# A macaron RWKV block on one core: late weight split cut in six pieces, and the engines' instruction orders rewritten

## The edit

The six pieces get a load semaphore each, and ScalarE's rounding of them and GpSimd's subtraction are put between other work, piece by piece. The first ScalarE piece now stands before the first pipelined chunk, the last one after `sigmoid_exp(0)`. The orders of the flat passes and of the steady pass are rewritten on all four engines; no operation is added or dropped. Cut to its core, with the parts of the flat passes around the split:

```diff
-        l_par, l_lut, l_sq, l_late = (sem(f"l_{n}") for n in ("par", "lut", "sq", "late"))
+        l_par, l_lut, l_sq = (sem(f"l_{n}") for n in ("par", "lut", "sq"))
+        l_late = [sem(f"l_late{n}") for n in range(KC + KH // 2)]
...
             for k in range(KC):
-                sp.dma_start(raw_ck[:, k], wck[:, k]).then_inc(l_late, 16)
-            sp.dma_start(raw_cv[0], wcv[:, 0:2]).then_inc(l_late, 16)
+                sp.dma_start(raw_ck[:, k], wck[:, k]).then_inc(l_late[k], 16)
+            sp.dma_start(raw_cv[0], wcv[:, 0:2]).then_inc(l_late[KC], 16)
 
             sp.wait_ge(p1_dn, EARLY * KI)
             for k in range(1, KH // 2):
-                sp.dma_start(raw_cv[k], wcv[:, 2 * k:2 * k + 2]).then_inc(l_late, 16)
+                sp.dma_start(raw_cv[k], wcv[:, 2 * k:2 * k + 2]).then_inc(l_late[KC + k], 16)
...
@@ TensorE, the steady pass @@
                 time_mix(b, 0)
                 transposes(2, c, z12_tok, (a_xn2, c + 1))
+                time_mix(b, 1)
                 down(1, d, it)
-                time_mix(b, 1)
                 time_mix(b, 2)
-                transposes(3, f, z03_tok, (v_zl[3], f + 1))
                 ck(c, 0, it)
                 ck(c, 1, it)
                 ck(c, 2, it)
+                cr(c)
+                transposes(3, f, z03_tok, (v_zl[3], f + 1))
                 ck(c, 3, it)
-                cr(c)
-                gate_up(("C", 0), f, it)
                 cv(c, 0)
                 cv(c, 1)
+                gate_up(("C", 0), f, it)
...
@@ TensorE, the flat passes ahead of the steady ones @@
             gate_up(("A", 2), 1, -1)
             time_mix(0, 0)
+            transposes(0, 2, z03_tok, (v_zl[0], 3))
             down(0, 1, 0)
-            transposes(0, 2, z03_tok, (v_zl[0], 3))
+            time_mix(0, 1)
+            transposes(1, 1, z12_tok, (a_xn1, 2))
             gate_up(("A", 0), 2, 0)
-            time_mix(0, 1)
+            gate_up(("A", 1), 2, 0)
             time_mix(0, 2)
-            transposes(1, 1, z12_tok, (a_xn1, 2))
-            gate_up(("A", 1), 2, 0)
             gate_up(("A", 2), 2, 0)
             att_out(0)
...
-            def split_late_raws():
-                act.wait_ge(l_late, 16 * NRAW)
-                for raw, hi, _ in raws:
+            def split_late_raws(n0, n1):
+                for n in range(n0, n1):
+                    raw, hi, _ = raws[n]
+                    act.wait_ge(l_late[n], 16)
                     split_hi(hi, raw).then_inc(a_raw, 1)
 
...
@@ ScalarE, the flat passes @@
             down_hi(2)
-            normalise(0, 0, z03_tok, xs[:, EARLY + 0], [(p_t[0], 0)])
+            split_late_raws(0, 1)
             early_silu(5, 1)
-            decay()
+            z_hi(0, 0, 0)
             act.activation(warm[:], mhalf[:, 0:TT], ACT.Exp)
-            z_hi(0, 0, 0)
+            silu(("A", 0), 0, -2)
             normalise(0, 1, z03_tok, xs[:, EARLY + 1], [(p_t[0], 1)])
-            silu(("A", 0), 0, -2)
-            normalise(1, 0, z12_tok, xs[:, 0], [(p_t[2], -1)])
+            split_late_raws(1, 2)
             hidden_hi(("A", 0), 0, [(p1_dn, EARLY * KI), (p_dn[0], 0)])
             silu(("A", 1), 0, -2)
+            silu(("A", 2), 0, -2)
+            tail_lo()
             hidden_hi(("A", 1), 0, [(p1_dn, EARLY * KI), (p_dn[0], 0)])
-            silu(("A", 2), 0, -2)
+            hidden_hi(("A", 2), 0, [(p1_dn, EARLY * KI), (p_dn[0], 0)])
             z_hi(0, 1, 0)
-            tail_lo()
-            hidden_hi(("A", 2), 0, [(p1_dn, EARLY * KI), (p_dn[0], 0)])
+            split_late_raws(2, 3)
+            split_late_raws(3, 4)
+            normalise(1, 0, z12_tok, xs[:, 0], [(p_t[2], -1)])
             affine(1, 0, xn1, v_cy1, a_cy1, a_xn1, "ln1_w", "ln1_b", [(v_xm, 0)])
             normalise(0, 2, z03_tok, xs[:, EARLY + 2], [(p_t[0], 2)])
             silu(("A", 0), 1, -1)
             hidden_hi(("A", 0), 1, [(p1_dn, EARLY * KI), (p_dn[0], 1)])
             silu(("A", 1), 1, -1)
-            normalise(1, 1, z12_tok, xs[:, 1], [(p_t[2], 0)])
             hidden_hi(("A", 1), 1, [(p1_dn, EARLY * KI), (p_dn[0], 1)])
             silu(("A", 2), 1, -1)
+            split_late_raws(4, 5)
             hidden_hi(("A", 2), 1, [(p1_dn, EARLY * KI), (p_dn[0], 1)])
-            split_late_raws()
             z_hi(0, 2, 0)
+            normalise(1, 1, z12_tok, xs[:, 1], [(p_t[2], 0)])
             wkv_exps(0, 0)
+            wkv_exps(0, 1)
+            affine(1, 1, xn1, v_cy1, a_cy1, a_xn1, "ln1_w", "ln1_b", [(v_xm, 3)])
             silu(("A", 0), 2, 0)
-            wkv_exps(0, 1)
             silu(("A", 1), 2, 0)
-            affine(1, 1, xn1, v_cy1, a_cy1, a_xn1, "ln1_w", "ln1_b", [(v_xm, 3)])
             sigmoid_exp(0)
+            hidden_hi(("A", 0), 2, [(p1_dn, EARLY * KI), (p_dn[0], 2)])
+            split_late_raws(5, 6)
             silu(("A", 2), 2, 0)
-            hidden_hi(("A", 0), 2, [(p1_dn, EARLY * KI), (p_dn[0], 2)])
+            hidden_hi(("A", 1), 2, [(p1_dn, EARLY * KI), (p_dn[0], 2)])
             carry_state(1)
             act.activation(warm[:], mhalf[:, 0:TT], ACT.Exp)
-            hidden_hi(("A", 1), 2, [(p1_dn, EARLY * KI), (p_dn[0], 2)])
...
@@ VectorE, the flat passes @@
             wkv_scans(0, 0)
             wkv_scans(0, 1)
-            product(("A", 1), 2, 0)
+            stats_x1(2)
+            product(("A", 0), 2, 0)
             wkv_new(0)
+            time_dx(1)
             wkv_old(0)
-            time_dx(1)
             wkv_sum(0)
             wkv_sigmoid(0)
+            product(("A", 1), 2, 0)
             wkv_reciprocal(0, 0)
             wkv_reciprocal(0, 1)
+            zero_second()
             wkv_ratio(0)
-            product(("A", 2), 2, 0)
             tmix_whole(1, 0)
             tmix_whole(1, 1)
-            zero_second()
+            product(("A", 2), 2, 0)
...
@@ GpSimd, the flat passes @@
             rsqrt(0, 0)
+            down_lo(0)
+            split_raws(0, 1)
+            down_lo(1)
+            down_lo(2)
             rsqrt(0, 1)
-            down_lo(0)
+            rsqrt_double(0)
             rsqrt(0, 2)
-            rsqrt_double(0)
-            down_lo(1)
+            hidden_lo(("A", 0), 0)
             normed(0)
-            hidden_lo(("A", 0), 0)
-            down_lo(2)
             hidden_lo(("A", 1), 0)
+            hidden_lo(("A", 2), 0)
+            split_raws(1, 2)
+            split_raws(2, 3)
+            split_raws(3, 4)
             rsqrt_double(1)
-            hidden_lo(("A", 2), 0)
-            rsqrt(0, 3)
             hidden_lo(("A", 0), 1)
             hidden_lo(("A", 1), 1)
+            split_raws(4, 5)
+            rsqrt(0, 3)
             hidden_lo(("A", 2), 1)
-            split_raws(0, NRAW)
             denominator(0)
+            split_raws(5, 6)
             hidden_lo(("A", 0), 2)
+            hidden_lo(("A", 1), 2)
             both(0)
             rsqrt(2, 0)
-            hidden_lo(("A", 1), 2)
```

More of the change, by code:

```diff
@@ L587, in _ @@
             early_transposes(0)
+            early_transposes(1)
             early_gate_up(0, 0)
-            early_transposes(1)
             early_gate_up(0, 1)
@@ L592, in _ @@
             early_down(0, 0)
+            early_gate_up(1, 1)
             early_down(0, 1)
-            early_gate_up(1, 1)
             early_down(0, 2)
+            early_gate_up(2, 0)
             early_down(0, 3)
-            early_gate_up(2, 0)
             early_down(1, 0)
+            early_gate_up(2, 1)
             early_down(1, 1)
-            early_gate_up(2, 1)
             early_down(1, 2)
@@ L603, in _ @@
             early_down(1, 3)
+            early_gate_up(3, 1)
             early_down(2, 0)
             early_down(2, 1)
-            early_gate_up(3, 1)
             early_down(2, 2)
+            early_gate_up(4, 0)
             early_down(2, 3)
-            early_gate_up(4, 0)
             early_down(3, 0)
@@ L612, in _ @@
             early_down(3, 1)
+            early_gate_up(5, 0)
             early_down(3, 2)
-            early_gate_up(5, 0)
             early_down(3, 3)
@@ L647, in _ @@
             transposes(2, 0, z12_tok, (a_xn2, 1))
+            time_mix(1, 2)
             down(0, 2, 1)
-            time_mix(1, 2)
-            cr(0)
-            transposes(1, 2, z12_tok, (a_xn1, 3))
             ck(0, 0, 1)
             ck(0, 1, 1)
-            transposes(0, 3, z03_tok, (v_zl[0], 4))
+            transposes(1, 2, z12_tok, (a_xn1, 3))
             ck(0, 2, 1)
+            cr(0)
             ck(0, 3, 1)
             cv(0, 0)
+            transposes(0, 3, z03_tok, (v_zl[0], 4))
             cv(0, 1)
@@ L672, in _ @@
             ck(1, 1, 2)
+            transposes(1, 3, z12_tok, (a_xn1, 4))
             ck(1, 2, 2)
@@ L680, in _ @@
             gate_up(("C", 1), 0, 2)
+            att_out(2)
             cv(1, 2)
-            att_out(2)
             gate_up(("C", 2), 0, 2)
@@ L690, in _ @@
             transposes(2, 6, z12_tok, (a_xn2, 7))
+            time_mix(7, 1)
             down(1, 4, 7)
```

(260 more changed lines are left out.)

36 lines of the change are left out of this document (18 added, 18 removed).

## The computation

```python
x = x + 0.5 * ffn(layernorm(x))          # h = silu(x Wgate) * (x Wup), 688 wide; out = h Wdown
x = x + attn(layernorm(x))
x = x + 0.5 * ffn(layernorm(x))

def attn(x):
    xn = ln1(x); xk, xv, xr = mixes of xn with xn one token back
    k, v, r = xk Wk, xv Wv, sigmoid(xr Wr)
    att = wkv(time_decay, time_first, k, v)      # a scan over time
    x = x + (r * att) Wo
    xn2 = ln2(x); ck, cr = mixes of xn2 with xn2 one token back
    h = square(relu(ck Wck))                     # 1024 wide
    return x + sigmoid(cr Wcr) * (h Wcv)
```

## Baseline

| | before |
|---|---|
| median of 3 runs | 429.55 us (429.3 to 429.56) |
| the profiled execution | 429.1 us, span 427.3 us |
| TensorE busy | 381.7 us, 89% |
| VectorE busy | 323.3 us, 76% |
| ScalarE busy | 290.0 us, 68% |
| GpSimd busy | 200.6 us, 47% |
| mean granted TensorE clock | 0.976 |
| reciprocals of chunk 0 on VectorE, 134.40 us on | 3.37 us |
| raw_cv loads landed | by about 92 us |

### One profiled run, no edit

How to read it: one execution, slowest core, us unless ns; L and a number is a source line. 1 busy time by engine, 2 the same in 40 slices (tenths; PEclk the granted TensorE clock), 3 DMA queues, 4 the chain that set the end, 5 groups by cost and what they waited for, 6 DMA issues and landing times. The chain is left out here.

```text
span 427.3 us, 7557 instructions
## 1 busy us (share of the span) xinstructions
PE 381.7 (89%) x2644; PEld 352.4 (82%) x2644; DVE 323.3 (76%) x586; ACT 290.0 (68%) x518; POOL 200.6 (47%) x284
## 2 busy tenths in 40 slices
PE   0259899997993999999999999999999999999986
PEld 0237688687982789999999999999999999999975
DVE  4889997643848679688889979979979988754322
ACT  5999977554799286488397487577677668455423
POOL 5400000166583545646357566575574654745513
PEclk9997999999997699999999999999999999999999
DMA  7900003020000000000000000000000000000000
GB/s 212 302 6 1 2 0 118 7 74 2 2 0 0 2 1 2 2 0 2 0 27 2 2 26 2 1 17 11 1 2 25 2 2 26 2 2 25 2 26 25
DMA packets 10245, 10.21 MB, mean 24 GB/s; under 512 B 1456, under 2 KB 8800, under 8 KB 10208
## 3 DMA queue, kind: packets, MB, share of 16 engines
q1 hardware_dynamic: 10208, 9.74, 7.3%
HBM read 7.64 MB, written 2.10 MB: 23 GB/s over the span
## 5 line engine op out<-in xcount | busy, mean ns | idle before, releaser
L1761 POOL TENSOR_TENSOR hid_lo<-hval,hid_hi 128x512 fp32r<-128x512 f32 x56 | 75.5, 1360 | 47.9 <-ACT hid_hi L733 47.9
L396 PE MATMUL gu<-z_hi,w_gu_hi 128*128 128x256 f32 (+1 forms) x264 | 68.3, 290 | 2.8 <-ACT z_hi L733 2.4
L396 PE MATMUL gu<-z_hi,w_gu_lo 128*128 128x256 f32 (+1 forms) x264 | 65.2, 279 | 0.0
L733 ACT CAST hid_hi<-hval 128x512 fp32r<-128x512 f32 x68 | 41.9, 617 | 29.1 <-DVE hval L1253 15.8
L396 PEld LDWEIGHTS gu<-z_hi,w_gu_hi 128*128 128x128 f32 (+1 forms) x264 | 49.3, 187 | 4.0 <-issue 2.8
L743 ACT ACTIVATE leaf<-bits,lutb,lutd 128x512 f32<-128x512 int32 (+1 forms) x69 | 48.2, 771 | 3.9 <-DVE bits L1154 3.2
L396 PEld LDWEIGHTS gu<-z_hi,w_gu_lo 128*128 128x128 f32 (+1 forms) x264 | 49.3, 187 | 0.3
L1724 POOL TENSOR_TENSOR veps<-mv,eps 128x2 f32<-128x2 f32 x20 | 4.0, 199 | 94.6 <-DVE mv L1229 87.6
L396 PE MATMUL gu<-z_lo,w_gu_hi 128*128 128x256 f32 (+1 forms) x264 | 44.3, 278 | 0.0
L1243 DVE TENSOR_TENSOR hval<-sil,gu 128x512 f32<-128x512 f32 x24 | 16.2, 674 | 26.9 <-ACT sil L878 24.6
L396 PEld LDWEIGHTS gu<-z_lo,w_gu_hi 128*128 128x128 f32 (+1 forms) x264 | 36.4, 187 | 0.1
(11 more groups left out here) (199 smaller groups left out, 1137.9 us busy)
## 6 DMA issues: line engine op xcount, KB each, us to landing
out<-xs SPq DMA_DIRECT2D x8, 256.0 KB, 2.1
w_sq<-in_square SPq DMA_DIRECT2D x5, 256.0 KB, 3.5
xs<-in_x SPq DMA_DIRECT2D x2, 512.0 KB, 4.9
xs<-in_x SPq DMA_DIRECT2D x4, 256.0 KB, 5.5
raw_ck<-in_wck SPq DMA_DIRECT2D x2, 512.0 KB, 4.3
raw_cv<-in_wcv SPq DMA_DIRECT2D x4, 256.0 KB, 3.5
idx_gu<-in_gate SPq DMA_DIRECT2D x5, 128.0 KB, 3.8
idx_gu<-in_up SPq DMA_DIRECT2D x5, 128.0 KB, 4.4
```

The costliest lines, as they stand in the source:

```text
L396: mm = pe.matmul(o, l, m, start=first, stop=last, skip_group_check=True)
L733: return act.copy(dst, src)
L1761: pool.tensor_tensor(hid[1][:, hid_pair(tile)], whole, hid[0][:, hid_pair(tile)].bitcast(F32), ALU.subtract).then_inc(lo_of(stage, p, 1)[0 ...
```

## A guess before measuring

TensorE was taken to bound the kernel from about 147 us on, and chunk 0's attention, through ScalarE's list, before that. 6 us (earlier start), 1.5 (clock) and 1 (early phase, tail) sum to 8.5, giving 421 us, range 416 to 427.

## Measured

Change in run time: -1.7%.

The changed kernel takes 421.88 us (median; 420.65 to 423.43), the one before 429.56 us beside it; the ratio is 0.9834, with a 95% interval of 0.9802 to 0.9866. The profiled execution is the fastest of the four: it took 420.65 us, its span is 418.9 us. The forecast was 421 us, in a range of 416 to 427 us.

What follows compares the result with a forecast made beforehand.

Steps and rivals of the forecast that it cites:

- the hole at 131 to 138 us: On TensorE, one wait of 7.32 us for the attention of chunk 0; predicted to shrink to about 3 us.
- the earlier attention: Chunk 0: `er` about 6 us earlier on ScalarE, so all behind the attention on TensorE starts some 6 us earlier.
- the clock: TensorE products behind the hole, at half clock: a shorter hole gives back at most 3.8 us, counted as 1.5.
- the early phase and tail: The kernel's early phase and its tail: counted together as a gain of 1 us.
- ScalarE's list alone decides: Chunk 0's attention hangs on ScalarE's list: roundings, then exponentials in turn with SiLUs; `er` about 6 us earlier.
- 3.7 us of roundings: ScalarE ahead of chunk 0's exponentials: five of six roundings moved away, some 3.7 us, less 0.6 for the piece staying close.
- two table loads: ScalarE, chunk 0: both sets of exponentials side by side and the SiLUs side by side save two table loads, 2.6 us.
- The way to the other side: Steady passes: VectorE's new order makes TensorE wait 2.2 us in each of five, 11 us, ending at 432; slower 0.07.

## Review

### Why the prediction was right, and what it had not seen

**The cause.** The gain comes from the attention of chunk 0 being ready 6.95 us earlier (multiplied at 131.59 us, before at 138.54), while TensorE waits for it; 1.1 us of that come from the early phase. Behind that place TensorE is full up to the last chunks, so the earlier start is kept. A kernel with only the new orders between the early phase and the first steady pass, the weight pieces spread among them, had a ratio of 0.987 (0.983 to 0.992) to the kernel before; the whole change has 0.983 (0.980 to 0.987).

**What bounds the kernel: right.** The prediction said that TensorE is full in the steady passes and that only the hole at 131 to 138 us is to be had. In 200 to 230 us it works 29.97 of 30 us after, 30.00 before. Over all the steady passes the lead grows only from 9.4 us (key product of chunk 2) to 10.0 us (chunk 7).

**The sum: right in total, in part by luck.** The prediction counted 6 us for the earlier attention, 1.5 for the clock, 1 for the early phase and tail, and gave 421 us; measured were 421.88 us. In the profiled execution the attention came 6.95 us earlier, 5.85 without the 1.1 us of the early phase. TensorE's wait for it fell from 7.32 to 4.48 us, not to 3, as TensorE reached it 4.1 us earlier (127.1 against 131.2 us), not 1 to 2. The clock gave back 0.2 us in the attention's products (3.57 for 3.78) and 1.8 in the next (1.96 for 3.75). The tail gave nothing and took 1.6 us, since the clock there fell to 0.83 behind the wait for the last chunk. So the early phase and the tail together cost 0.5 us where 1 was counted as a gain, and the clock gave 0.5 more than was counted. The working of the 6 us has a slip that changes little: the 3.7 us for five of the six roundings leave out the one that stays close ahead already, and 0.6 us were taken off for it again. Executions of the changed kernel lie between 420.65 and 423.43 us, with mean clocks from 0.983 to 0.992.

**The step that failed: that ScalarE's list alone decides.** The prediction took 3.7 us of roundings and two table loads (2.6 us) off ScalarE's list and let `er`, the exponentials of bankC that stand last in it, and with them the attention, come earlier by that. `er` did come 7.68 us earlier, but VectorE waits for it in neither kernel. In the kernel before VectorE waited 1.83 us for a SiLU, started that product at 130.42 us and then worked without a gap up to the attention's ratio; `er` ended at 133.50 us, just as VectorE came to it (133.67). In the changed kernel the product that waits for a SiLU starts at 122.86 us, 7.56 us earlier, and the way from there to the attention product is 0.6 us longer: that makes the 6.95 us. Neither saving on ScalarE is worth anything by itself. With only the pieces spread the kernel before became slower (ratio 1.0084; 432.04 us beside 429.29): ScalarE waited 4.57 us for transposes that stood behind a down product on TensorE, and `er` came at 133.89 us in place of 132.90. In the kernel before these transposes ended at 118.34 us and the roundings 0.3 us later, so the roundings held up next to nothing. With only the exponentials side by side it became slower too (ratio 1.0050; 431.58 us), as VectorE had the product with the postponed SiLU ahead of the scans and waited 7.32 us for it. With both it was still slower (431.59 us). What makes them pay is the rest of the rewriting: on TensorE the transposes go ahead of the down product (put back alone in the changed kernel, the ratio goes from 0.983 to 0.994), and on VectorE the scans go ahead of the product with the SiLU (by the traces; not put back alone).

**What it left out: GpSimd.** The prediction did not speak of GpSimd's six subtractions, 9.8 us in one go in the kernel before. In the new order VectorE has two mixes of chunk 0 there. With only GpSimd's first five pieces put back in a block the changed kernel took 427.85 us, a ratio of 0.9986: the two mixes took 5.87 us in place of 0.87. In the kernel before the same block did no such harm, because VectorE stood idle or worked on one operand from PSUM nearly all through it. So the new orders need GpSimd's subtractions spread. They need ScalarE's roundings spread too, as far as the traces tell: with both blocks put back `z_hi` started at 116.40 us, and where only the transposes made it as late (116.62 us) the kernel took 425.43 us, a ratio of 0.9938. ScalarE's block by itself was not run; with both blocks (429.85 us, ratio 0.9995) its delay is hidden behind GpSimd's. That the VectorE operations with two SBUF inputs are the ones held up agrees with the Trainium skill, SBUF — State Buffer, section Who interferes with whom: such an instruction contends with a GpSimd instruction that reads SBUF, one with at most one SBUF input outside the two-port modes does not. The trace agrees on both: the mix (two SBUF inputs) was stretched, `z_lo<-bankT,z_hi` (one from PSUM) took 0.68 us in the middle of the block.

**The way to the other side.** The prediction's strongest case for a slower kernel was that VectorE's new order in the steady passes makes TensorE wait 2.2 us a pass. No such wait is in the profile after: in 170 to 290 us TensorE works 119.97 of 120 us.

**Open.** How the gain divides between TensorE's, VectorE's and GpSimd's exchanges is not a sum: TensorE's exchange put back alone costs 4.5 us (ratio 0.9938 less 0.9834, of 429 us), GpSimd's pieces in a block alone 6.5 us (0.9986 less 0.9834), of a gain of 7.1. VectorE's exchange (scans ahead of the product) was not put back alone; its part is read from the 7.32 us wait in the kernel with the exponentials side by side. Nor did a kernel run that is the one before with only these few edits together, so it is not shown that the rest of the new orders between the early phase and the first steady pass adds nothing.

### What to carry to other kernels

When several engines run fixed lists, follow the late result back on every engine before pricing a move: an operation taken off one list gains only up to the next thing that list waits for. Here two savings of 3.7 and 2.6 us on ScalarE made the kernel 0.8% and 0.5% slower when made alone, and gave 7 us together with exchanges on TensorE, VectorE and GpSimd. The last arrival is not always the cause: `er` came last and held up nobody, and what set the time was a SiLU that VectorE's list had ahead of more urgent work. Work on GpSimd that nobody waits for is not free either: cut it in pieces and keep it away from places where VectorE reads two SBUF operands on the critical way.

### What the hardware showed that was not expected

A VectorE operation that GpSimd holds up can stay held up over several GpSimd instructions. With all six pieces in a block in the changed kernel, one mix of 128x256, which takes about 0.45 us elsewhere, started at 117.62 us and took 6.33 us, while GpSimd ended one instruction at about 118.6 us and began four more of some 1.27 us each; VectorE was not let in between. In the changed kernel itself a subtraction `dx<-xn` of 128x512 takes 2.19 us, where it otherwise takes 0.68, beside three of the pieces:

```profile
102.57 2.19 DVE L1348 TENSOR_TENSOR dx<-xn 128x512 f32<-128x512 f32 x1 [1.08 <-ACT xn L826]
```

```profile
99.29 2.40 POOL L1710 TENSOR_TENSOR w_ck_lo<-raw_ck,w_ck_hi 128x1024 fp32r<-128x1024 f32 x1
101.66 2.55 POOL L1710 TENSOR_TENSOR w_cv_lo<-raw_cv,w_cv_hi 128x512 fp32r<-128x512 f32 x2
104.17 0.64 POOL L1745 TENSOR_TENSOR veps<-mv,eps 128x2 f32<-128x2 f32 x1
```

It ends at 104.76 us; with 0.68 us of its own it would have begun at about 104.1 us, when the third of them was ending.

It goes the other way as well. In the kernel before with only the pieces spread, a GpSimd subtraction of 128x512 took 2.89 us from 113.81 us on, where it otherwise takes 1.28, beside four mixes of VectorE that took no longer than usual (1.66 us from 113.87 us on). The down product ahead of the transposes then waited 0.52 us for GpSimd.
